# A third set of query, key and value buffers: stacks loaded two head groups ahead in a two-layer transformer kernel

**Profile.** The page is one execution under the profiler, slowest core; times in us unless marked ns, Lnnn a source line. Parts: engine busy times, 40 slices in busy tenths (PEclk is TensorE's granted clock), DMA queues, the critical chain, the costliest instruction groups (busy, mean ns, idle before and its releaser), DMA issues.

```text
span 1061.4 us, 18656 instructions
## 1 busy us (share of the span) xinstructions
PE 832.5 (78%) x4971; PEld 415.3 (39%) x4971; DVE 789.3 (74%) x1940; ACT 493.7 (47%) x980; POOL 341.6 (32%) x448
## 2 busy tenths in 40 slices
PE   2658778577648888888888888888888888788887
PEld 1346455455313333342433434333343433334354
DVE  5786868877498877777768787876777787687834
ACT  0324333242104555645546565554645555464653
POOL 4332443726261323323122232223322231332312
PEclk9889889899757988989889899988988898898989
DMA  6000020101321202020110102201020210201002
GB/s 199 8 1 2 1 60 0 34 26 30 60 73 18 31 2 32 1 31 14 17 31 1 31 1 31 30 1 31 1 31 2 30 26 4 31 1 31 1 15 66
DMA packets 26893, 27.50 MB, mean 26 GB/s; under 512 B 3024, under 2 KB 20304, under 8 KB 26704
## 3 DMA queue, kind: packets, MB, share of 16 engines
q1 hardware_dynamic: 26832, 26.87, 12.6%
HBM read 18.08 MB, written 8.39 MB: 25 GB/s over the span
## 4 chain that ended last, share of the span: by engine, by line
PE 53%; DVE 20%; issue 12%; ACT 5%; DMA 5%; POOL 2%; SPq 1%; DVEq 1%; ACTq 0%; POOLq 0%
PE PC L773 12%; PE PB L748 11%; PE PA L737 8%; PE PD L795 5%; DMA area<-kparts 5%; DVE PA L1555 5%; ACT area L1124 3%; PE PA L626 2%; PE PA L618 2%; PE PA L580 2%; PE PD L805 2%; PE PD L813 2%; SPq L488 1%; DVE area L1421 1%; PE PC L554 1%
## 5 line engine op out<-in xcount | busy, mean ns | idle before, releaser
L1555 DVE CUSTOM_DVE_ANT_0 PA<-PA,strip 128x896 f32<-128x896 f32 (+7 forms) x512 | 383.5, 776 | 137.1 <-PE PA L737 107.1
L1124 ACT ACTIVATE area<-PB 128x512 f32<-128x512 f32 (+1 forms) x608 | 328.9, 577 | 325.9 <-PE PB L748 321.1
L737 PE MATMUL PA<-area 96*128 96x512 bf16 (+3 forms) x768 | 217.8, 355 | 88.3 <-DVE area L1555 65.2
L1285 POOL TENSOR_SCALAR_AFFINE_SELECT area<-area 128x256 f32<-128x256 f32 (+1 forms) x224 | 101.6, 457 | 533.1 <-ACT area L1124 533.1
L748 PE MATMUL PB<-area 99*128 99x512 bf16 (+3 forms) x768 | 224.5, 350 | 17.5 <-ACT area L1124 15.0
L773 PE MATMUL PC<-area 128*32 128x512 f32 (+3 forms) x1536 | 177.9, 538 | 0.1
L737 PEld LDWEIGHTS PA<-area 96*128 96x128 bf16 x768 | 68.9, 102 | 165.7 <-DVE area L1555 115.4
L748 PEld LDWEIGHTS PB<-area 99*128 99x128 bf16 x768 | 70.5, 102 | 154.3 <-ACT area L1124 111.8
L554 PE MATMUL PC<-ident,area 128*128 128x128 f32 x128 | 22.8, 307 | 75.0 <-DVE area L1453 44.0
L1555 DVE DVE_READ_ACCUMULATOR2_ANT area<- 128x1 f32 x512 | 72.5, 142 | 0.0
L795 PE MATMUL PD<-w_gu,area 128*128 128x176 f32 x256 | 60.2, 364 | 4.4 <-ACT area L1060 4.0
(11 more groups left out here) (143 smaller groups left out, 1109.7 us busy)
## 6 DMA issues: line engine op xcount, KB each, us to landing
qparts<-area SPq DMA_DIRECT2D x24, 128.0 KB, 2.3
kparts<-area SPq DMA_DIRECT2D x24, 128.0 KB, 2.3
area<-qparts SPq DMA_DIRECT2D x16, 192.0 KB
area<-kparts SPq DMA_DIRECT2D x16, 192.0 KB
x_all<-in SPq DMA_DIRECT2D x4, 512.0 KB, 3.6
area<-qparts SPq DMA_DIRECT2D x16, 128.0 KB
area<-kparts SPq DMA_DIRECT2D x16, 128.0 KB
out<-area SPq DMA_DIRECT2D x8, 256.0 KB, 2.3
```

The lines of the kernel that those rows point to most:

```text
L737: last = mm(PA[:, max_bank(u) + s0 // 512, 0:sw], qst[par][0:KA, j, tb * P:(tb + 1) * P], kst[par][0:KA, j, s0:s0 + sw], start=True, stop= ...
L1124: av(probs[:, k % SLOTS, hp * p:hp * (p + 1), off:W], PB[:, (BEFORE[k] + p) % 2, 0:hp * w].rearrange("p (h t) -> p h t", h=hp), ACT.Exp).t ...
L1285: nc.gpsimd.affine_select(out=pr, in_=pr, pattern=[[0, HG // nm], [1, P]], compare_op=ALU.is_ge, fill=0.0, base=0, channel_multiplier=-1). ...
L1555: v.tensor_tensor_reduce(scores, scores, strip[:, T - w:T], 1.0, -3.4e38, ALU.add, ALU.max, mx[:, tb // CT, tb % CT, j:j + 1]).then_inc(ma ...
```

**Starting point.**

- median of 3 runs: 1062.0 us (1060.48 to 1064.38)
- profiled execution, its time: 1063.3 us
- its span: 1061.4 us
- TensorE matmuls busy: 832.5 us, 78%
- VectorE busy: 789.3 us, 74%
- ScalarE busy: 493.7 us, 47%
- GpSimd busy: 341.6 us, 32%
- mean granted TensorE clock: 0.896 of full speed
- chain that ended last: TensorE, VectorE, issue, ScalarE, DMA: 53%, 20%, 12%, 5%, 5%
- of it the load of kparts into the key stack: 5%

**Computes.**

```
x  = L0_attn_x                                    # [4, 1024, 128]
xn = layernorm(x)
x  = x + L0_attn(xn) + L0_ffn(xn)
xn = layernorm(x)
q, k, v = heads of rmsnorm(xn) * scale @ Wq, Wk, Wv        # 16 heads of 8
q, k = rope(q), rope(k)
w  = softmax(q k^T / sqrt(8) + causal mask)
x  = x + (w v) @ Wo + fp4(silu(fp4(xn) Wg) * (fp4(xn) Wu)) Wd
```

**Change tried.** There are three sets of `qst`, `kst` and `vg`. At the start of group n, SyncE loads the stacks of group n + 2 into the set that group n - 1 has left; those of group 1 are issued ahead of group 0. GpSimd may fill the values of a group one group earlier. GpSimd clears the third set after the first phase, since it lies where that phase's parts were. The loop now has four turns of three groups each, and group 0 and groups 13, 14 and 15 stand outside it. The area in SBUF grows from 31600 to 32800 words per partition. The arithmetic is the same.

```diff
+NST = 3
-AREA = 31600
+AREA = 32800
...
+        vg.append(w2([TT, HG, 32]))
+        qst.append(w2([HG, T], BF16))
+        kst.append(w2([HG, T], BF16))
...
         def groups(eng, body):
             body(0, 0, True, False)
-            with eng.Fori(0, (NG - 2) // 2) as m:
-                body(2 * m + 1, 1, False, False)
-                body(2 * m + 2, 0, False, False)
-            body(NG - 1, 1, False, True)
+            with eng.Fori(0, (NG - 4) // NST) as m:
+                for i in range(NST):
+                    body(NST * m + i + 1, (i + 1) % NST, False, False)
+            for n in range(NG - 3, NG):
+                body(n, n % NST, False, n == NG - 1)
...
             sp.wait_ge(parts_out, 1 + 96 * NCH * B)
+            sp.wait_ge(stage_in, 96)
+            load_stack(1, 1)
             def sp_group(n, par, first, final):
-                if not final:
+                if first:
+                    sp.wait_ge(stacks_set, 4)
+                if not (isinstance(n, int) and n + 2 >= NG):
                     if not first:
                         sp.wait_ge(scored, NP_ * n)
-                    load_stack(n + 1, 1 - par)
+                    sp.wait_ge(stage_in, 96 * (n + 2))
+                    load_stack(n + 2, (par + 2) % NST)
                 load_m(n, par, 1)
                 if not final:
-                    load_m(n + 1, 1 - par, 0)
+                    load_m(n + 1, (par + 1) % NST, 0)
...
-                            score_max(n + 1, 1 - par, u)
+                            score_max(n + 1, (par + 1) % NST, u)
...
-                                probs_v(n - 1, 1 - par, NS + k - LAG)
+                                probs_v(n - 1, (par + 2) % NST, NS + k - LAG)
...
-                        if not first:
-                            pool.wait_ge(pv_done, NS * n)
-                        load_v(n + 1, 1 - par)
+                        if not (isinstance(n, int) and n < NST - 1):
+                            pool.wait_ge(pv_done, NS * (n + 2 - NST))
+                        load_v(n + 1, (par + 1) % NST)
...
             end_x(0)
+            pool.wait_ge(parts_out, 1 + 96 * NCH * B)
+            fill_stacks((2,), 2)
+            nc.gpsimd.memset(vg[2][:, :, :, :], 0.0).then_inc(stacks_set, 1)
+            pool.wait_ge(stacks_set, 5)
+            nc.gpsimd.memset(vg[2][:, :, :, D:D + 1], 1.0).then_inc(stacks_set, 1)
+            pool.wait_ge(stacks_set, 6)
             groups(pool, pool_group)
```

**Forecast.** From group 1 TensorE's matmuls bound the kernel, stopped at group starts by stack waits or jumps. Gains of 30 and 19 us, less 1 to 2, gave 47; 5 off for varying groups left 42: 1020 us, range 1005 to 1042.

**Effect.** The edit saved 4.0% of the run time.

| | before | after |
|---|---|---|
| median of 4 executions | 1062.24 us | 1031.8 us (1016.22 to 1041.32) |
| ratio, 95% interval | | 0.9602 (0.9534 to 0.9669) |
| mean granted clock of the executions | 0.896 in the profiled one | 0.924, 0.920, 0.905, 0.903, shortest first |

The kernel is faster. The ratio is taken from the two shorter executions, 1016.22 and 1023.79 us; the two longer ones had a lower mean clock and are left out of it.

What follows compares the result with a forecast made beforehand.

Steps and rivals of the forecast that it cites:

- price of the jumps: Three-group loop jumps back 3 times instead of 6; 3 groups go from 47.5 to 41.3 us, gaining 19 us.
- The main cause: the load one group earlier: At starts of groups without a jump, TensorE's wait for stacks goes; 8 groups gain 3.8 us each, 30 us.
- The price of a wait is more than its length: At a group's start without a jump: 1.5 us for the wait, 2.3 us because TensorE's clock should stay up.
- The clock should stay up: TensorE's clock, about 0.5 for some 6 us after a standstill, stays up; a group without a jump takes 41.3 us.
- The way to a slower kernel: Larger loop body makes engines wait for instructions at every group's start: about 1080 us; chance of slower 0.06.
- The filling of the third set: Costs GpSimd some 6 us before its first mask, should be hidden; 1 to 2 us allowed.

Runs made afterwards that it cites:

- the kernel without jumps: The changed kernel (three sets, early loads) with all 16 groups written out, no loop in the second phase: 995.52 us, ratio 0.9349 to the kernel before.

**Why the prediction was right, and where it was not.**

The prediction was 1020 us (1005 to 1042); the kernel took 1031.8 us, and by the ratio 0.9602 of 1062.24, 1020 us. Its range and its mechanism were right: the load one group earlier takes away a wait and the fall of the clock behind it. Its price of the jumps was wrong in one step. That the ratio gives 1020 us to the microsecond is luck: eight executions of the changed kernel ran from 1016 to 1041 us.

**The main cause: the load one group earlier.** Right. With the load alone put back to one group ahead, and the third set and the new loop kept, the kernel took 1066.66 us, ratio 1.0001, against 0.9607 on the same chip for the whole change: all 42 us (0.0394 of 1065.44). Before, TensorE waited 20.1 us in 8 waits for the stacks; after, no such wait is left, and no transfer is on the chain that ended last.

**The price of a wait is more than its length.** Right. The forecast was 1.5 us for the wait and 2.3 us for TensorE's clock, which falls to 0.5 for some us behind it. With the loop written out and the late load kept, eight unused matmuls in the wait alone took the kernel from 1043.14 to 1018.73 us, and the clock of the groups from 0.92 to 0.97. That is about half of the 45 us that a late load costs there, though the clock still fell in seven of 13 groups. Single groups give the two prices: 44.0 to 44.7 us with the late load, 41.5 to 41.8 with it where the added matmuls kept the clock at 1.00, and 40.2 with the early load at 1.00. An estimate from these is some 2.7 us for the clock and 1.5 for the wait. The Trainium skill, "TensorE: Matmul & The Clock Gate", section "HAM oscillation — how this bites in real kernels", describes a matmul loop in which each wait for a transfer makes the next stretch of matmuls start at the lower clock; the trace agrees, with 0.56 after such a wait of the kernel before.

**"The clock should stay up" held only in part.** A group without a jump was put at 41.3 us. In the trace nine of them averaged 42.0: from 40.4 us to 44.6. One at a mean clock of 1.00 took 40.65 us and one at 0.89 took 44.57. Over 11 such groups the 0.7 us are some 8 us; the forecast took 5 off for this. The clock still falls behind jumps, and in the kernel without jumps in every second group, behind waits of 0.37 to 0.73 us. The other groups there have the same waits and keep their clock; why is not known. The changed kernel's executions spread from 1016 to 1041 us mainly by their clocks, from 0.929 down to 0.903. Those of the kernel before first lay within 4 us, and 13 on another chip from 1060.3 to 1071.6.

**The step that was wrong: a jump that is left costs no more than before.** The forecast gave 19 us to three jumps fewer (three groups from 47.5 to 41.3 us) and nothing to the three jumps that stay. In the traces a group with a jump averaged 46.9 us before (the 47.5 was read from one group) and a group without one 42.0 after, so three such groups gain some 15 us. But the three that still jump took 50.5, 48.5 and 48.4 us, some 7 us more together: at a jump of the three-group loop TensorE itself stands 3.9 us. With the 8 groups that lose their wait (45.2 us before, 42.0 after: some 26 us) the estimate from these groups is a gain of 34 us, and the two traced executions differ by 36 (1063.3 and 1027.45 us).

What a jump costs depends on what else stops the group. With the late load, half the jumps in the larger loop gained nothing (ratio 1.0001). Where a jump went, the wait for the stacks that it had hidden came out (11 waits, 30.1 us, for 8, 20.1 us), which left little to gain, and the dearer jumps took that. With the late load and all groups written out, six jumps went and the kernel before gained 24 us, 4 us for each. With the early load there is no wait to come out: the changed kernel written out took 995.52 us, ratio 0.9349, some 27 us less for three jumps, 9 us for each.

**The way to a slower kernel** was that larger code makes the engines wait at every group's start. They wait only at jumps; written out altogether, groups take 40.2 and 41.8 us.

**The filling of the third set** was put at 1 to 2 us. In the trace it cost nothing on the way: GpSimd fills from 313.0 to 319.6 us and then still waits 6.1 us for ScalarE before its first mask, and the group behind group 0 starts 0.5 us later than before (364.18 for 363.67). These are the lines:

```profile
313.00 3.54 POOL L1164 MEMSET area<- 128x2048 f32 x2 [1.66 <-DMA kparts<-area]
...
319.46 0.15 POOL L1315 MEMSET area<- 128x32 f32 x1
325.75 0.41 POOL L1299 TENSOR_SCALAR_AFFINE_SELECT area<-area 128x256 f32<-128x256 f32 x1 [6.14 <-ACT area L1133]
```

**What to carry to other kernels.**

Price a wait of TensorE by the stretch behind it as well: read the granted clock in the windows that follow, and compare a whole group with and without the fall. When one engine's standstill hides another wait, neither is worth its own length; ask what comes out when one of them goes. A loop whose body grows can pay as much more at each jump as it saves by jumping less often, so take the price from a trace of the new loop.

**What the hardware showed that was not expected.**

A jump costs more with a body of three groups than with one of two. With two, VectorE alone stood 3.9 us with nothing in the profile to wait for; with three, TensorE stood 3.9 us and SyncE's first load took 3.2 us, not 1.2. The queues that load instructions moved 1.25 MB (0.79 on q8 and 0.46 on q14), and 0.63 MB before (0.25 and 0.38). The Trainium skill, "Runtime: NRT & Kernel Launch", section "Instruction fetch mechanics", says: "Branching breaks sequential prefetch." The traces agree: TensorE stands 3.8 to 3.9 us at each of the three jumps, and with the code written out no such stand is left.

The times of the packets in the two traces say more. With two groups in the loop, q8 moved none from 438 to 1007 us, nearly the whole of the loop, and q14 moved one about 2 us after the start of each group with a jump, where VectorE stands. With three groups, q8 moved packets all through the loop, two of them at each jump. That fits code of TensorE that stays loaded with two groups and is loaded anew with three. But the trace does not name the engine that a queue serves, and no body of another size was tried.

Unused matmuls can pay: 8 per group, in a wait for a transfer, gave back 24 us, because the clock stayed up in more of the groups. Four per group in a shorter wait of the fastest kernel gave at most 8 us.
